# Cross-attention block: moving projections, operand splits and loads between neighbouring pairs

**Profile.** How to read it: one execution, slowest core, us unless ns; L and a number is a source line. 1 busy time by engine, 2 the same in 40 slices (tenths; PEclk the granted TensorE clock), 3 DMA queues, 4 the chain that set the end, 5 groups by cost and what they waited for, 6 DMA issues and landing times.

```text
span 797.6 us, 16983 instructions
## 1 busy us (share of the span) xinstructions
PE 751.5 (94%) x5555; PEld 630.6 (79%) x5555; DVE 591.0 (74%) x1349; ACT 563.5 (71%) x783; POOL 181.6 (23%) x186
## 2 busy tenths in 40 slices
PE   5848899999999999999999999999999999999998
PEld 4735779788887978888797978879797888879687
DVE  4737777787787878778787878778777877868453
ACT  3617677787767777786777778677777778677832
POOL 3311214130321314031131412122141303112130
PEclk8659999999999999999999999999999999999999
DMA  8686849486685949577594948668494967749100
GB/s 263 162 113 156 120 142 138 148 142 149 145 136 158 154 126 142 139 152 142 149 151 138 134 134 156 135 155 138 146 140 149 139 147 145 132 125 132 32 27 28
DMA packets 93831, 108.87 MB, mean 136 GB/s; under 512 B 9316, under 2 KB 63832, under 8 KB 93784
## 3 DMA queue, kind: packets, MB, share of 16 engines
q1 hardware_dynamic: 93046, 107.94, 68.1%
q10 hardware_dynamic: 754, 0.53, 0.4%
HBM read 77.61 MB, written 30.83 MB: 136 GB/s over the span
## 4 chain that ended last, share of the span: by engine, by line
PE 46%; issue 22%; DMA 13%; DVE 9%; ACT 4%; POOL 3%; SPq 2%; POOLq 0%; DVEq 0%; ACTq 0%
PE A L895 12%; PE F L895 10%; PE ST L966 6%; PE A L975 5%; DMA xin<-in_x 4%; DVE shift L692 3%; DMA sd<-cT_lo 3%; DMA QM<-sd 2%; PE ST L948 2%; PE F L1020 2%; PE A L991 2%; PE F L1022 2%; PE F L1021 2%; DVE o_tok L740 2%; ACT g_hi L566 2%
## 5 line engine op out<-in xcount | busy, mean ns | idle before, releaser
L532 ACT ACTIVATE probs<-ST 78x512 f32<-78x512 f32 x256 | 137.7, 588 | 59.6 <-PE ST L966 55.5
L1020 PE MATMUL F<-w_hi,g_hi 128*128 128x256 f32 x480 | 138.5, 288 | 0.0
L1021 PE MATMUL F<-w_lo,g_hi 128*128 128x256 f32 x480 | 133.8, 279 | 0.0
L1022 PE MATMUL F<-w_hi,g_lo 128*128 128x256 f32 x480 | 133.8, 279 | 0.0
L618 DVE TENSOR_TENSOR g_lo<-g_f,g_hi 128x512 fp32r<-128x512 f32 x128 | 88.4, 690 | 40.8 <-ACT g_hi L566 38.0
L552 ACT ACTIVATE QM<-mask_u 77x2048 fp32r<-77x2048 uint8 x64 | 116.9, 1898 | 0.0
L445 POOL TENSOR_TENSOR xin<-xin,projb 128x1024 f32<-128x1024 f32 x16 | 38.2, 2388 | 313.8 <-DVE g_lo L618 299.4
L966 PE MATMUL ST<-QM,KM 127*78 127x256 f32 x512 | 94.8, 296 | 13.5 <-DMA QM<-sd 6.6
L966 PEld LDWEIGHTS ST<-QM,KM 127*78 127x78 f32 x512 | 58.7, 147 | 50.2 <-ACT probs L532 33.0
L1020 PEld LDWEIGHTS F<-w_hi,g_hi 128*128 128x128 f32 x480 | 90.3, 188 | 6.2 <-issue 6.2
L1021 PEld LDWEIGHTS F<-w_lo,g_hi 128*128 128x128 f32 x480 | 90.5, 189 | 0.0
(11 more groups left out here) (174 smaller groups left out, 1829.8 us busy)
## 6 DMA issues: line engine op xcount, KB each, us to landing
QM<-qd SPq DMA_DIRECT2D x48, 512.0 KB, 14.5
o_tok<-in_x SPq DMA_DIRECT2D x16, 512.0 KB, 4.1
xs<-in_xT SPq DMA_DIRECT2D x16, 512.0 KB, 17.9
qd<-q_hi SPq DMA_DIRECT2D x32, 256.0 KB, 2.1
qd<-q_lo SPq DMA_DIRECT2D x32, 256.0 KB, 2.0
xin<-in_x SPq DMA_DIRECT2D x16, 512.0 KB, 5.0
QR<-qd SPq DMA_DIRECT2D x16, 480.0 KB, 5.2
out<-xin SPq DMA_DIRECT2D x30, 256.0 KB, 8.9
```

The source lines that it names most:

```text
L532: act.activation(probs[:, quad % NSLOT, 2 * (p % 2):2 * (p % 2) + 2], ST[p % 2][0:MX].rearrange("p (h n) -> p h n", n=N), ACT.Exp, scale=S ...
L1020: pe.matmul(dst, g_hi[:, k, tok], w2_hi[:, k], start=(k == 0), stop=False)
L1021: pe.matmul(dst, g_hi[:, k, tok], w2_lo[:, k], start=False, stop=False)
L1022: last = pe.matmul(dst, g_lo[:, k, tok], w2_hi[:, k], start=False, stop=(k == HC - 1))
```

**Old kernel.**

| what | value |
|---|---|
| profiled execution, its own time | 799.43 us |
| span of its trace | 797.6 us |
| PE busy | 751.5 us (94%) |
| PE weight loads busy | 630.6 us (79%) |
| DVE busy | 591.0 us (74%) |
| ACT busy | 563.5 us (71%) |
| POOL busy | 181.6 us (23%) |
| 118 to 164 us: span, PE busy | 46.00, 45.20 us |
| 400 to 446 us: span, PE busy | 46.00, 45.11 us |

**Reference program.**

```python
xq = layer_norm(x, qn_w, qn_b); ctx = layer_norm(context, cn_w, cn_b)   # x (32,256,256), context (32,77,256)
q = (xq @ q_w).reshape(B, N, H, D)                                       # H = D = 16
kv = (ctx @ kv_w).reshape(B, M, 2, H, D)
attn = softmax(where(mask, neg, einsum('bnhd,bmhd->bhnm', q, k) * scale))
out = einsum('bhnm,bmhd->bnhd', attn, v).reshape(B, N, C) @ proj_w + proj_b
x = x + out
h = layer_norm(x, n2_w, n2_b)
return x + gelu(h @ fc1_w + fc1_b) @ fc2_w + fc2_b                       # hidden 1024, float32
```

**Modification.**

- PE starts a body with k's product for pair j+1, then two scores, q's first half, two scores, q's second half, and from there attention, scores and pairs of fc2 steps in turn. Before, it started with the transposes of the context (cT) and had k and q between later scores.
- The transposes cT for pair j+2 now stand behind fc1's fifth column block, where the transposes of the x scale (scale_rows) stood; scale_rows for pair j+2 now stands between the scores 7 and 8 of body j.
- VectorE splits the context of pair j+2 among fc1's evacuations and x of pair j+2 behind q's low parts, both one pair ahead.
- h, q's low part and shiftT have memory of their own, so that some waits fall away. ScalarE takes k's high part first in a body.
- SP issues x (twice) ahead of the context, all at the body's start, and waits for q's high and low stores apart.
- GpSimd takes rstd of x ahead of o's low parts. Where there is no fc2 yet (body 0), PE runs one warming product per step, 16 in place of 8, and 13 in place of 8 ahead of body 0. The first cT and the first two splits of pair 1 move ahead of the loop.
- The scratch for dynamic DMA in the constructor is set to 1024. Semaphore declarations, shiftT's memory and the waits of q_high, high_o and cT_split, changed to match, are left out below.

```diff
@@ -84,12 +84,14 @@
         hn = o_tok[:].rearrange("p q n e -> p (q n e)").rearrange("p (t c) -> p t c", c=C)
         xa = hn
         xT_hi, xT_lo = sb("xT_hi", [P, KC, TN], F32R), sb("xT_lo", [P, KC, TN], F32R)
-        hT_hi, hT_lo = xT_hi, xT_lo
+        hT_hi, hT_lo = sb("hT_hi", [P, KC, TN], F32R), sb("hT_lo", [P, KC, TN], F32R)
         cT_hi, cT_lo = sb("cT_hi", [P, KC, NB * MX], F32R), sb("cT_lo", [P, KC, NB * MX], F32R)
+        oT_first = sb("oT_hi0", [P, G, N], F32R), sb("oT_lo0", [P, G, N], F32R)
         with ExitStack() as before_o:
-            q_hi, q_lo = (before_o.enter_context(nc.sbuf_tensor(n, [P, G, TN], F32R)) for n in ("q_hi", "q_lo"))
-        oT_hi = [sb(f"oT_hi{b}", [P, G, N], F32R) for b in range(NB)]
-        oT_lo = [sb(f"oT_lo{b}", [P, G, N], F32R) for b in range(NB)]
+            q_hi = before_o.enter_context(nc.sbuf_tensor("q_hi", [P, G, TN], F32R))
+        oT_second = sb("oT_hi1", [P, G, N], F32R), sb("oT_lo1", [P, G, N], F32R)
+        q_lo = sb("q_lo", [P, G, TN], F32R)
+        oT_hi, oT_lo = (oT_first[0], oT_second[0]), (oT_first[1], oT_second[1])
         k_hi, k_lo = sb("k_hi", [P, G, NB, MX], F32R), sb("k_lo", [P, G, NB, MX], F32R)
 
         QM = sb("QM", [SROWS, H, TN], F32R)
...
@@ -315,19 +318,24 @@
                     sp.dma_start(kd[part].rearrange("(g p) n -> p g n", p=P),
                                  src[:].bitcast(F32).rearrange("p g b m -> p g (b m)")).then_inc(k_stored, 16)
 
-            def store_q(j, g):
-                for part, src, done in ((0, q_hi, q_hi_done), (1, q_lo, q_lo_done)):
-                    sp.wait_ge(done, G * j + g + 1)
-                    sp.dma_start(qd[part, g * P:(g + 1) * P], src[:, g].bitcast(F32)).then_inc(q_stored, 16)
+            def store_q_high(j, g):
+                sp.wait_ge(q_hi_done, G * j + g + 1)
+                sp.dma_start(qd[0, g * P:(g + 1) * P], q_hi[:, g].bitcast(F32)).then_inc(q_hi_stored, 16)
+
+            def store_q_low(j, g):
+                sp.wait_ge(q_lo_done, G * j + g + 1)
+                sp.dma_start(qd[1, g * P:(g + 1) * P], q_lo[:, g].bitcast(F32)).then_inc(q_lo_stored, 16)
 
             def gather_q_for_maxima(j):
-                sp.wait_ge(q_stored, Q_STORES * (j + 1))
+                sp.wait_ge(q_hi_stored, Q_STORES * (j + 1))
                 sp.dma_start(QR[M:RROWS, 0:RG - 1].bitcast(F32),
                              qd[0, 0:(RG - 1) * QROWS].rearrange("(g r) n -> r g n", r=QROWS)).then_inc(qr_loaded, 16)
                 sp.dma_start(QR[M:RROWS, RG - 1].bitcast(F32), qd[0, H * D - QROWS:]).then_inc(qr_loaded, 16)
 
             def gather_q_for_scores(j):
                 sp.wait_ge(s_mm, PB * j)
+                sp.wait_ge(q_hi_stored, Q_STORES * (j + 1))
+                sp.wait_ge(q_lo_stored, Q_STORES * (j + 1))
                 for a, part in enumerate((0, 1, 0)):
                     sp.dma_start(QM[M + a:SHIFT:3].bitcast(F32),
                                  qd[part].rearrange("(h d) n -> d h n", d=D)).then_inc(qm_loaded, 16)
...
@@ -364,18 +374,19 @@
 
             def body(j, par, mlp, prep, ahead):
                 if ahead:
+                    load_xa(j + 2)
+                    load_xT(j + 2)
                     load_ctx(j + 2)
-                    load_xa(j + 2)
                 if prep:
                     store_k(j + 1)
-                    store_q(j + 1, 0)
+                    store_q_high(j + 1, 0)
+                    store_q_low(j + 1, 0)
                     gather_k_for_maxima(sp, j + 1)
-                    store_q(j + 1, 1)
+                    store_q_high(j + 1, 1)
                     gather_q_for_maxima(j + 1)
+                    store_q_low(j + 1, 1)
                     gather_k_for_scores(sp, j + 1)
                     gather_q_for_scores(j + 1)
-                if ahead:
-                    load_xT(j + 2)
                 if mlp:
                     store(j - 1, 1 - par, 0)
                 if ahead:
...
@@ -469,10 +480,10 @@
 
             def body(j, par, mlp, prep, ahead):
                 add_proj_b(j, par)
+                if ahead:
+                    rstd_x(j + 2)
                 low_o(j, 0)
                 low_o(j, 1)
-                if ahead:
-                    rstd_x(j + 2)
                 rstd_h(j, 0)
                 rstd_h(j, 1)
                 add_fc2_b(j, par)
...
@@ -582,13 +595,13 @@
             spread_shift(act, 0)
 
             def body(j, par, mlp, prep, ahead):
+                if prep:
+                    k_high(j + 1)
                 for p in range(PB):
                     exp(j, p)
+                    if prep and p == 1:
+                        q_high(j + 1, 0)
                     if prep and p == 3:
-                        k_high(j + 1)
-                    if prep and p == 5:
-                        q_high(j + 1, 0)
-                    if prep and p == 9:
                         q_high(j + 1, 1)
                 high_o(j, 0, j + 2 if prep else j + 1)
                 if prep:
...
@@ -658,7 +670,7 @@
 
             def xT_split(j):
                 dve.wait_ge(xs_done, KC * (j + 1))
-                dve.wait_ge(f1_mm, least(HC * (j - 1)))
+                dve.wait_ge(q_mm, G * j)
                 for k in range(KC):
                     dve.tensor_copy(xT_hi[:, k], xs[:, k]).then_inc(xT_hi_done, 1)
                 for k in range(KC):
...
@@ -817,21 +829,24 @@
             shifts(0)
             normalise_ctx(1)
             scale_x(1, SCALE_ROWS)
+            cT_split(1)
+            xT_split(1)
 
             def body(j, par, mlp, prep, ahead):
-                if prep:
-                    cT_split(j + 1)
-                    xT_split(j + 1)
                 if mlp:
                     g_low(j - 1, HC - 1)
+                if ahead:
+                    ln_stats(j + 2)
                 if prep:
                     k_low(j + 1)
                     q_low(j + 1, 0)
                 if ahead:
-                    ln_stats(j + 2)
                     ln_moments(j + 2)
                 if prep:
                     q_low(j + 1, 1)
+                if ahead:
+                    scale_x(j + 2, SCALE_ROWS)
+                    xT_split(j + 2)
                 o_tokens(j, 0)
                 o_columns(j, 0)
                 o_tokens(j, 1)
...
@@ -873,7 +888,7 @@
                 for k in range(2, HC - 4):
                     g_low(j, k)
                 if ahead:
-                    scale_x(j + 2, SCALE_ROWS)
+                    cT_split(j + 2)
                 for k in range(HC - 4, HC - 2):
                     g_low(j, k)
                 g_high(j, HC - 2)
...
@@ -1077,77 +1092,85 @@
             for r in range(RBANKS):
                 maxima(0, r)
             shift_transpose(0)
+            pe.wait_ge(xs_done, 2 * KC)
+            cT(1)
             pe.wait_ge(setup_done, ALL_READY)
             pe.wait_ge(shift_stored, 16)
-            keep_warm(F[0], 8)
+            keep_warm(F[0], 13)
 
             def body(j, par, mlp, prep, ahead):
 
-                pe.wait_ge(hT_lo_done, KC * j)
+                def fill(k):
+                    if mlp:
+                        fc2(j - 1, k // HC, k % HC)
+                    else:
+                        keep_warm(F[0], 1)
+
                 pe.wait_ge(v_done, j + 1)
                 if prep:
-                    pe.wait_ge(xs_done, KC * (j + 2))
-                    cT(j + 1)
-                    pe.wait_ge(shiftT_done, j + 1)
-                early = 3 if prep else HC - 2
-                ahead_of_scores = 0 if prep else 3
-                if mlp:
-                    for k in range(ahead_of_scores):
-                        fc2(j - 1, 0, k)
+                    k_proj(j + 1)
+                elif mlp:
+                    for k in range(3):
+                        fill(k)
                 scores(j, 0)
                 scores(j, 1)
-                if mlp:
-                    for k in range(ahead_of_scores, early):
-                        fc2(j - 1, 0, k)
+                if prep:
+                    pe.wait_ge(gelu_done, least(HC * j - 1))
+                    q_proj(j + 1, 0)
+                elif mlp:
+                    for k in range(3, 6):
+                        fill(k)
                 scores(j, 2)
                 scores(j, 3)
                 if prep:
-                    k_proj(j + 1)
+                    pe.wait_ge(g_hi_done, least(HC * j - 2))
+                    q_proj(j + 1, 1)
                 scores(j, 4)
                 scores(j, 5)
-                if prep:
-                    pe.wait_ge(gelu_done, least(HC * j - 1))
-                    q_proj(j + 1, 0)
                 pe.wait_ge(gelu_done, HC * j)
                 attend(j, 0)
                 attend(j, 1)
+                if prep:
+                    fill(0)
+                    fill(1)
                 scores(j, 6)
                 scores(j, 7)
                 if prep:
-                    q_proj(j + 1, 1)
+                    fill(2)
+                    fill(3)
```

(54 more changed lines are left out.)

**Predicted.** The prediction took TensorE to bound the repeated body, idle only at a pair's start. From 802 us it took 5 us for the hole and added 10 us for the new wait: about 806 us, range 794 to 818.

**Effect.** Run time went up by 2.6%.

The changed kernel takes 822.17 us (median of 4 executions, 817.96 to 825.49), the kernel before 801.25 us beside it (median of 4). The ratio is 1.0262, 95% interval 1.0203 to 1.0321: slower by 21 us, where 806 us, at most 818, was forecast.

What follows compares the result with a forecast made beforehand.

Steps and rivals of the forecast that it cites:

- The hole at a pair's start: TensorE idles 0.77 us at a pair's start; k's product and half of q's win 0.4 us per body, 5 us.
- The mechanism of the loss: At x's scale transposes, TensorE waits for late context load, statistics, low parts, moments and rstd: 10 us in 13 bodies.
- the size of the wait: TensorE's new wait at the scale transposes for x: about 0.8 us per body, 10 us in 13 bodies.
- The clock: At a pair's start the granted clock is already 1.00, so nothing is to be had from it.
- The way to the other side: Loads land before VectorE is free, no new wait, hole closes more fully: 796 us; faster by over 0.5% had chance 0.37.

**Why the prediction was wrong.**

The main cause of the loss is a new wait of TensorE, 22.1 us in 13 bodies, at the transposes that spread x's scale, and it comes from the order of three loads. The change issues the context last, behind two loads of x, and VectorE takes the context's statistics first. With the context's load put first and nothing else altered the kernel took 793.91 us instead of 822.17, the wait was 1.9 us, and the kernel before took 801.01 us beside it.

**The hole at a pair's start.** It was said that TensorE is idle 0.77 us at each pair's start, behind ScalarE's table load of 1.28 us, and that k's product and half of q's would win 0.4 us per body, 5 us. The size was right, the cause only half of it. In the kernel before the first half of the hole was a wait for something else:

```profile
425.33 0.70 PE L966 MATMUL ST<-QM,KM 127*78 127x256 f32 x4 [0.41 <-DMA QM<-sd]
```

These 0.41 us are a wait of the first score for a load, that of the row shifts into QM; only the 0.33 us ahead of the third score, two microseconds later, were ScalarE's. In the changed kernel k's product runs while that load lands, and the wait for it is gone (6.6 us in all before); of ScalarE's part 0.16 us are left. With the context loaded first a body takes 45.31 us, before 45.76 (scale transposes at 145.28 and 694.40 us, 12 bodies apart): 0.45 us per body, after what was left there of the wait for rstd, 1.9 us in all. In time 801.01 less 793.91 is 7 us.

**The mechanism of the loss.** It was said that the context lands late, that the scale transposes must wait for statistics, low parts, moments and rstd, and that this outweighs the gain. This was right. The trace has this chain link by link, and two runs cut it: with the context loaded first the wait is 1.9 us, and with the transposes two scores and two fc2 steps later it is 4.1 us. With seven warming products put into the wait the kernel takes 821.58 us, as long as with the idle wait, so it is rstd, and not TensorE's own work, that sets the time there.

**The step that failed: the size of the wait.** The prediction put it at 0.8 us per body, 10 us in all. It measured 1.70 us, 22.1 us in all. The 0.8 us is not what the prediction's own terms give. The context was to land four to five us into the body, statistics, low parts, moments and rstd were to take some 6 us more, and TensorE was to arrive after about 9 us: 4.5 + 6 - 9 is 1.5 us, between 1 and 2. In 13 bodies that is 20 us, and the sum would have been about 817 us, not 806. The terms themselves were fair. In the body that starts with k's product at 481.70 us the statistics began 5.6 us in (487.32), the chain took 5.45 us (487.32 to 492.77), and TensorE arrived at 491.10, 9.4 us in: 5.6 + 5.45 - 9.4 is the wait of 1.67 us within 0.02. The landing was the one that came late, by about 1 us. The context was ready for VectorE 6.6 us after its issue, as the last of four loads, 1.7 MB, issued within 2.4 us; the two loads just ahead of it, of 512 KB each, landed 5.8 and 6.6 us after theirs (medians of the page), and the DMA share in these stretches was 1.08 and 0.98. The Trainium skill, "DMA: Bandwidth & Descriptors", section "Queues, rings and completion order", says that each engine takes the descriptors of one queue's ring in order; the trace agrees with it here, since xin landed at 483.7 us, x at 485.2, its second load at 486.8, and VectorE had the context at 487.3, the order of their issue.

**The clock.** It was said that nothing was to be had from the clock, as it was 1.00. That left out what the new wait does to it. Behind three of the 13 waits, of 2.05, 2.21 and 1.83 us, the granted clock fell to 0.50 for some 3 to 7 us. The body with the first drop took 50.05 us (395.81 to 445.86), 2.7 us more than 45.31 and its wait of 2.07 us explain; that with the second 48.00 us, 1.4 us more by the same sum; the third lies behind the last of these bodies, and what stands behind that point took 136.3 us, 2.6 more than the 133.7 with the context first. That makes about 7 us in this execution, an estimate from the traces. Filling the wait with products removed the drops, and from the first scale transposes to the end the execution was then 4.9 us shorter; but its start was 7.0 us longer, and the time stayed at 821.58 us. So the drops cost some 5 to 7 us by the traces, and no run shows this in its time.

**The sum with measured terms.** From the span with the context first, 791.5 us: 20.2 us of waits and about 7 us of clock give 818.7, and the changed kernel's span is 818.4. (The 7 us were read against this same run, so this says that no large term is missing, not that each is exact.) From the kernel before to the span with the context first: 0.45 us in 13 bodies is 5.9 us, and 797.6 less 791.5 is 6.1.

**The way to the other side.** Named was that the loads land before VectorE is free, the wait is nil, and the kernel ends at 796 us. This did not happen, but it is nearly what one moved load brought, 793.91 us, though VectorE still waited 18.4 us for the context there.

**What to carry to other kernels.**

Issue loads in the order in which their first readers stand in the reader's list, since they share the engines one behind the other: here 154 KB behind two loads of 512 KB cost 28 us. Where an instruction of the busiest engine is moved forward, follow its operands back to the last load and count from that load's landing; when the new wait is the difference of two long sums, write the subtraction out and give it an error as wide as that of the sums: here the written terms gave 1 to 2 us and 0.8 was used, which in 13 bodies made 10 us. And before it is moved back again, look at what its result lets go: 1.2 us later the same transposes delayed the output projection, and the kernel took 808.23 us instead of 793.91.

**What the runs showed of the hardware.**

Short waits can cost clock. Of 13 waits of 1.2 to 2.2 us ahead of otherwise busy stretches, three were followed by some 3 to 7 us at clock 0.50, and length alone does not say which: 2.07 us and two of 1.84 us had no drop, 1.83 us had one. In the kernel before and in the run with the context loaded first, the longest wait of TensorE behind the first 120 us is 1.02 and 0.66 us, and no stretch of 4 us from 100 to 760 us had a clock below 0.99.
